# Two-layer experts of a transformer kernel: weights applied to outputs instead of inner units, router folded into the expert stage, expert weights all resident

### What is the reference?

```python
def _L2_ffn_ref(x, Wr, br, W1, b1, W2, b2):          # router in front, one expert for each token
    xf = x.reshape(-1, D)                             # 1024 tokens x 128
    logits = xf @ Wr.T + br                           # 8 experts
    expert_idx = jnp.argmax(logits, axis=-1)
    h = jax.nn.relu(jnp.einsum('td,efd->etf', xf, W1) + b1[:, None, :])    # 512 inner units
    y = jnp.einsum('etf,edf->etd', h, W2) + b2[:, None, :]
    return y[expert_idx, jnp.arange(xf.shape[0])]

def _L3_ffn_ref(x, router_w, router_b, w1, b1, w2, b2):   # top 2, capacity 160 tokens for each expert
    gates = jax.nn.softmax(x_flat @ router_w + router_b, axis=-1)
    _, topk_idx = jax.lax.top_k(gates, 2)
    expert_mask = jax.nn.one_hot(topk_idx, E, dtype=jnp.int32).sum(1)
    pos = jnp.cumsum(expert_mask, axis=0) - 1
    expert_mask = expert_mask * (pos < capacity)
    valid = expert_mask > 0
    ...
    h = jax.nn.gelu(jnp.einsum('ecd,edh->ech', buf, w1) + b1[:, None, :], approximate=False)
    out = jnp.einsum('ech,ehd->ecd', h, w2) + b2[:, None, :]
    ...
    y = jnp.einsum('ned,ne->nd', gathered, gates * valid)

x = x + _L2_ffn_ref(_L2_cond2_ref(x, ...), L2_ffn_Wr, ...)
...
x = x + _L3_ffn_ref(_L3_cond2_ref(x, ...), L3_ffn_router_w, ...)
```

### Which lines change?

`route` and `expert_mlps` are replaced by one stage, `routed_mlps`. The loads of all eight experts are issued at its start. The router's logits are computed with the router matrix as the stationary operand, transposed, and its remaining small steps run while the first experts' steps run; the factors go to DRAM and back from there. ScalarE writes `hid` directly, with no multiplication behind it. Each expert accumulates in banks of its own (two sets in turn), and VectorE turns its sum, with the output bias added, times `cb` into a part: 16 operations of 128x512 instead of 64. GpSimd adds the parts of experts 1 to 6 and VectorE the last. Loops on the engines are unrolled. In the diff, removed lines that the listing above shows are left out.

```diff
--- before.py
+++ after.py
@@ -1328,176 +1328,6 @@
-def route(nc, name, x_cols, w, C, cT, softmax=True, temper=1.0, group=None, bias=None, top=2, norm=None,
...
@@ -2118,130 +1948,207 @@
         columns_out(nc, name + "_o", hidT, I[pre + "W2"], X, I[pre + "b2"], K=FCH)
 
-def expert_mlps(nc, name, x_cols, w1, b1, w2, b2, func, cT, c_scratch, dst):
+def routed_mlps(nc, name, x_cols, I, router, w1, b1, w2, b2, func, top, capacity, c_scratch, dst, C, early=None):
 
     FCH = w1.shape[2] // P
...
+    PER = FCH * B
+    STEPS = E * PER
+    TURN = 13 if capacity else 7
     with Stage(nc, name) as st:
...
+        w1s = st.sb("w1", [P, E, FCH * P])
+        w2s = st.sb("w2", [P, E, FCH, D])
+        b1s = st.sb("b1", [P, E, FCH])
         b2s = st.sb("b2", [E, D])
...
+        b2T = st.sb("b2T", [P, E])
+        wr = st.sb("wr", [P, E])
+        br = st.sb("br", [E, 1])
+        lt = st.sb("lt", [E, TOK])
+        s, r, oh1, oh2 = (st.sb(x, [P, NT, E]) for x in ("s", "r", "oh1", "oh2"))
+        m1, m2, den, place = (st.sb(x, [P, NT]) for x in ("m1", "m2", "den", "place"))
+        cT = st.sb("cT", [E, TOK])
+        cb = st.sb("cb", [P, E, TOK])
         hid = st.sb("hid", [P, 4, N])
...
+        part = st.sb("part", [P, 4, N])
+        ps = st.ps("ps", [P, 8, N])
+        L, cnt, tot = (ps[:, 3, n * NT * E:(n + 1) * NT * E].rearrange("p (t e) -> p t e", e=E) for n in range(3))
+        loaded, lt_out, b2_out, b2_in, lt_in, logits, chain, shifted, expd, mask_ready, counted = (
+            st.sem(x) for x in ("loaded", "lt_out", "b2_out", "b2_in", "lt_in", "logits", "chain", "shifted", "expd",
+                                "mask_ready", "counted"))
+        w_ready, turned, turned_in, stored, h_out, h_in, downed, y_out, scaled, added = (
+            st.sem(x) for x in ("w_ready", "turned", "turned_in", "stored", "h_out", "h_in", "downed", "y_out",
+                                "scaled", "added"))
+        w_in = [st.sem(f"w_in{e}") for e in range(E)]
+        cb_in = [st.sem(f"cb_in{e}") for e in range(E)]
         block = st.block()
 
         def step(j):
...
+            return j // PER, j % PER // B, j % B
 
         @block.sync
         def _(sp):
+            sp.dma_start(wr[:, :], I[router[0]]).then_inc(loaded, 16)
+            sp.dma_start(br[:, :], column(I[router[1]], E)).then_inc(loaded, 16)
+            sp.dma_start(b2s[:, :], b2).then_inc(loaded, 16)
+            for e in range(E):
+                sp.dma_start(w1s[:, e, :], w1[e, :, :]).then_inc(w_in[e], 16)
+                sp.dma_start(b1s[:, e, :], b1[e, :, :]).then_inc(w_in[e], 16)
+                sp.dma_start(w2s[:, e, :, :], w2[e, :, :].rearrange("(c p) n -> p c n", p=P)).then_inc(w_in[e], 16)
+            if early is not None:
+                early(sp)
+            sp.wait_ge(turned_in, 2)
             sp.dma_start(c_scratch, cT[:, :]).then_inc(stored, 16)
...
             sp.wait_ge(stored, 16)
...
+            for e in range(E):
+                sp.dma_start(cb[:, e, :], row_to_all(c_scratch[e:e + 1, :], TOK)).then_inc(cb_in[e], 16)
 
         @block.tensor
         def _(pe):
...
+            def up(j):
+                e, f, h = step(j)
+                if j % PER == 0:
+                    pe.wait_ge(w_in[e], 48)
+                if j >= 3:
+                    pe.wait_ge(h_in, j - 2)
+                pe.matmul(ps[:, j % 3, :], w1s[:, e, f * P:(f + 1) * P], x_cols[:, h * N:(h + 1) * N], start=True,
+                          stop=True).then_inc(h_out, 1)
+
+            def down(j):
+                e, f, h = step(j)
+                pe.wait_ge(h_in, j + 1)
+                if f == 0:
+                    if e == 1:
+                        pe.wait_ge(b2_in, 1)
+                    if e >= 2:
+                        pe.wait_ge(scaled, (e - 2) * B + h + 1)
+                last = pe.matmul(ps[:, 4 + e % 2 * B + h, :], w2s[:, e, f, :], hid[:, j % 4, :], start=f == 0,
+                                 stop=f == FCH - 1, skip_group_check=True)
+                last.then_inc(y_out if f == FCH - 1 else downed, 1)
+
+            def turn(h):
+                for t in range(h * TPB, (h + 1) * TPB):
+                    last = pe.transpose(ps[0:E, 3, (t % TPB) * P:(t % TPB + 1) * P], r[:, t, :], C.ident[:, :])
+                last.then_inc(turned, 1)
+
+            keep_busy(pe, ps[:, 0, :], C, 10)
+            pe.wait_ge(loaded, 48)
             for h in range(B):
...
+                pe.matmul(ps[0:E, 3 + 4 * h, :], wr[:, :], x_cols[:, h * N:(h + 1) * N], start=True, stop=True)\
+                    .then_inc(lt_out, 1)
+            pe.transpose(ps[:, 6, 0:E], b2s[:, :], C.ident[0:E, 0:E]).then_inc(b2_out, 1)
+            up(0)
+            pe.wait_ge(lt_in, 2)
+            for t in range(NT):
+                last = pe.transpose(L[:, t, :], lt[:, t * P:(t + 1) * P], C.ident[0:E, 0:E])
+            last.then_inc(logits, 1)
+            up(1)
+            for j in range(2, STEPS):
+                if capacity and j == 8:
+                    pe.wait_ge(mask_ready, 1)
+                    pe.matmul(cnt, C.upto[:, :], oh2[:, :, :], start=True, stop=True)
+                    pe.matmul(tot, C.ones[:, :], oh2[:, :, :], start=True, stop=True).then_inc(counted, 1)
+                if j == TURN:
+                    pe.wait_ge(w_ready, 1)
+                    turn(0)
+                if j == TURN + 2:
+                    pe.wait_ge(turned_in, 1)
+                    turn(1)
+                up(j)
+                down(j - 2)
+            down(STEPS - 2)
+            down(STEPS - 1)
 
         @block.scalar
         def _(act):
+            if top == 2:
+                load_table(act, st, ACT.Exp, x_cols[:, 0:1])
+            act.wait_ge(loaded, 48)
+            act.wait_ge(lt_out, 2)
+            act.activation(lt[:, N:2 * N], ps[0:E, 7, :], ACT.Identity, bias=br[:, 0:1]).then_inc(lt_in, 1)
+            if top == 2:
+                act.wait_ge(shifted, 1)
+                act.activation(s[:, :, :], s[:, :, :], ACT.Exp).then_inc(expd, 1)
             load_table(act, st, func, x_cols[:, 0:1])
...
+            for j in range(STEPS):
+                e, f, h = step(j)
+                if j % PER == 0:
+                    act.wait_ge(w_in[e], 48)
+                act.wait_ge(h_out, j + 1)
+                if j >= 4:
+                    ends = (j - 4) // PER * B + max((j - 4) % PER - (PER - B) + 1, 0)
+                    act.wait_ge(downed, j - 3 - ends)
+                    if ends:
+                        act.wait_ge(y_out, ends)
+                act.activation(hid[:, j % 4, :], ps[:, j % 3, :], func, bias=b1s[:, e, f:f + 1]).then_inc(h_in, 1)
+
+        @block.gpsimd
+        def _(pool):
+            for e in range(1, E - 1):
+                for h in range(B):
+                    n = e * B + h
+                    pool.wait_ge(scaled, n + 1)
+                    if e >= 2:
+                        pool.wait_ge(added, n - 2 * B + 1)
+                    pool.tensor_tensor(dst[:, h * N:(h + 1) * N], dst[:, h * N:(h + 1) * N], part[:, n % 4, :], ALU.add)\
+                        .then_inc(added, 1)
 
         @block.vector
         def _(dve):
...
+            link = Chain(dve, chain)
+
+            def over(x):
+                return x[:, :].unsqueeze(2).to_broadcast([P, NT, E])
+
+            dve.wait_ge(loaded, 48)
+            dve.wait_ge(lt_out, 1)
+            dve.tensor_scalar(lt[:, 0:N], ps[0:E, 3, :], br[:, 0:1], None, ALU.add).then_inc(lt_in, 1)
+            dve.wait_ge(b2_out, 1)
+            dve.tensor_copy(b2T[:, :], ps[:, 6, 0:E]).then_inc(b2_in, 1)
+            dve.wait_ge(logits, 1)
+            link(dve.tensor_copy(s[:, :, :], L))
+            if top == 2:
+                link(dve.tensor_reduce(m1[:, :], s[:, :, :], AX.X, ALU.max))
+                dve.tensor_tensor(s[:, :, :], s[:, :, :], over(m1), ALU.subtract).then_inc(shifted, 1)
+                dve.wait_ge(expd, 1)
+                link(dve.tensor_reduce(den[:, :], s[:, :, :], AX.X, ALU.add))
+                link(dve.reciprocal(den[:, :], den[:, :]))
+                link(dve.tensor_tensor(s[:, :, :], s[:, :, :], over(den), ALU.mult))
+            first_maximum(link, dve, s[:, :, :], m1[:, :], oh1[:, :, :], place[:, :], C)
+            if top == 1:
+                dve.tensor_copy(r[:, :, :], oh1[:, :, :]).then_inc(w_ready, 1)
+            else:
+                link(dve.scalar_tensor_tensor(out=r[:, :, :], in0=oh1[:, :, :], scalar=-4.0, in1=s[:, :, :],
+                                              op0=ALU.mult, op1=ALU.add))
+                first_maximum(link, dve, r[:, :, :], m2[:, :], oh2[:, :, :], place[:, :], C)
+                dve.tensor_tensor(oh2[:, :, :], oh1[:, :, :], oh2[:, :, :], ALU.add).then_inc(mask_ready, 1)
+                dve.wait_ge(mask_ready, 1)
+                link(dve.tensor_tensor(r[:, :, :], s[:, :, :], oh2[:, :, :], ALU.mult))
+                dve.wait_ge(counted, 1)
+                link(dve.memset(s[:, 0, :], 0.0))
```

(152 more changed lines are left out.)

21 lines of the change are left out of this document (removed).

### What does the profiler show before the change?

The page is one execution under the profiler, slowest core; times in us unless marked ns, Lnnn a source line. Parts: engine busy times, 40 slices in busy tenths (PEclk is TensorE's granted clock), DMA queues, the critical chain, the costliest instruction groups (busy, mean ns, idle before and its releaser), DMA issues. The chain is left out here.

```text
span 2348.1 us, 34236 instructions
## 1 busy us (share of the span) xinstructions
PE 1970.4 (84%) x10759; PEld 1080.1 (46%) x10820; DVE 1270.1 (54%) x3455; ACT 984.8 (42%) x2474; POOL 656.8 (28%) x737
## 2 busy tenths in 40 slices
PE   3799889969999766998588779978878786899698
PEld 2455545544564333555346534435445352555443
DVE  4777547737755463774656444354434435776243
ACT  1566236616633312662124423334434343565133
POOL 0177100008723201771020020024224130574000
PEclk8899979989999987999799889989999998899799
DMA  2720020012300002210000012100000005000121
GB/s 57 186 54 1 5 73 1 1 48 85 95 3 1 21 3 65 82 55 9 20 19 2 3 54 72 36 7 11 6 15 0 16 10 150 32 1 1 38 69 48
DMA packets 86281, 85.53 MB, mean 36 GB/s; under 512 B 23570, under 2 KB 63155, under 8 KB 86131
## 3 DMA queue, kind: packets, MB, share of 16 engines
q1 hardware_dynamic: 86130, 83.70, 12.7%
HBM read 82.96 MB, written 16.42 MB: 42 GB/s over the span
## 5 line engine op out<-in xcount | busy, mean ns | idle before, releaser
L117 ACT ACT_TABLE_LOAD x40 | 51.3, 1283 | 237.9 <-PEq L90 237.8
L801 ACT ACTIVATE l0b_at_S<-l0b_at_S,l0b_at_nmax 128x513 f32<-128x513 f32 (+3 forms) x128 | 71.2, 557 | 54.4 <-DVE l0b_at_nmax L845 38.6
L801 ACT ACTIVATE l1b_at_S<-l1b_at_S,l1b_at_nmax 128x513 f32<-128x513 f32 (+3 forms) x128 | 71.2, 557 | 54.3 <-DVE l1b_at_nmax L845 39.6
L801 ACT ACTIVATE l0a_at_S<-l0a_at_S,l0a_at_nmax 128x512 f32<-128x512 f32 (+3 forms) x128 | 71.0, 555 | 48.5 <-DVE l0a_at_nmax L845 48.5
L801 ACT ACTIVATE l3b_at_S<-l3b_at_S,l3b_at_nmax 128x513 f32<-128x513 f32 (+3 forms) x128 | 71.1, 556 | 46.2 <-DVE l3b_at_nmax L845 30.3
L801 ACT ACTIVATE l0c_at_S<-l0c_at_S,l0c_at_nmax 128x513 f32<-128x513 f32 (+3 forms) x128 | 71.2, 557 | 45.1 <-DVE l0c_at_nmax L845 29.1
L845 DVE CUSTOM_DVE_ANT_0 l0b_at_S<-l0b_at_psS,l0b_at_S,l0b_nnull 128x512 f32<-128x512 f32 (+3 forms) x128 | 65.0, 546 | 45.4 <-PE l0b_at_psS L735 34.0
L845 DVE CUSTOM_DVE_ANT_0 l1b_at_S<-l1b_at_psS,l1b_at_S,l1b_nnull 128x512 f32<-128x512 f32 (+3 forms) x128 | 65.0, 546 | 45.3 <-PE l1b_at_psS L735 33.6
L677 POOL TENSOR_TENSOR l1b_at_S<-l1b_at_bias,mask_bk 128x1024 f32<-128x1024 f32 (+1 forms) x64 | 87.7, 1404 | 0.0
L677 POOL TENSOR_TENSOR l0c_at_S<-l0c_T,mask_bf 128x1024 f32<-128x1024 f32 (+1 forms) x64 | 87.7, 1403 | 0.0
L677 POOL TENSOR_TENSOR l0b_at_S<-l0b_at_bias,mask_bk 128x1024 f32<-128x1024 f32 (+1 forms) x64 | 87.7, 1404 | 0.0
(11 more groups left out here) (1121 smaller groups left out, 4972.5 us busy)
## 6 DMA issues: line engine op xcount, KB each, us to landing
bias_copies_l0c<-bias_table_l0c SPq DMA_DIRECT2D x1, 5112.0 KB, 26.4
bias_copies_l0a<-bias_table_l0a SPq DMA_DIRECT2D x1, 5112.0 KB, 28.3
bias_copies_l3b<-bias_table_l3b SPq DMA_DIRECT2D x1, 5112.0 KB, 27.2
l0c_T<-bias_copies_l0c SPq DMA_DIRECT2D x4, 1024.0 KB, 8.9
l0a_T<-bias_copies_l0a SPq DMA_DIRECT2D x4, 1024.0 KB, 8.4
l0b_at_bias<-in_fside_16xSxS SPq DMA_DIRECT2D x16, 256.0 KB, 3.6
l1b_at_bias<-in_fside_16xSxS SPq DMA_DIRECT2D x16, 256.0 KB, 3.6
l2f_x_w<-in_L_ffn_W SPq DMA_DIRECT2D x16, 256.0 KB, 3.0
```

The source lines that it names most:

```text
L117: act.activation(st.sb(f"table_{func.name}{n}", [P, 1])[:, :], x, func, scale=0.0)
L801: act.activation(x, x, ACT.Exp, bias=nmax[:, s % 2, qt, h:h + 1], scale=-1.0, accum_out=rsum[:, s % 2, qt, h:h + 1]).then_inc(probs, 1)
```

### How long did it take before?

| | |
|---|---|
| measured, median of 3 | 2347.35 us (2344.11 to 2347.87) |
| the profiled execution | 2349.86 us |
| its span in the trace | 2348.1 us |
| PE (TensorE matmul) busy | 1970.4 us, 84% |
| DVE (VectorE) busy | 1270.1 us, 54% |
| ACT (ScalarE) busy | 984.8 us, 42% |
| POOL (GpSimd) busy | 656.8 us, 28% |

### What did the forecast say?

TensorE was taken to bound both expert loops, with the time ahead of the first expert matmul on the path. Gains of 13 us (layer 2) and 21.5 us (layer 3), together 34.5, less about 1 for semaphores, gave 2314 us, range 2304 to 2325.

### Faster or slower?

The kernel now needs 1.7% less time.

The changed kernel takes 2309.42 us (median of 4, 2301.72 to 2310.52) against 2347.61 us (median of 4, 2344.11 to 2347.93) for the one before, a ratio of 0.9834 with a 95% interval of 0.981 to 0.9857. It is 38.2 us faster. The profiled execution has a span of 2308.7 us.

A forecast was written before the change was run, and what follows sets the result against it.

The forecast's parts named there:

- The steps stay bound by TensorE and the multiplications were hidden: Both expert loops: a step starts every 1.72 us on TensorE; removing VectorE's hidden multiplications should not shorten it.
- 13 us in layer 2, 21.5 us in layer 3: Net gains of the stages, with first up matmul 6 and 7 us after first load, instead of 19.7 and 31.9 us.
- What the loop gets and gives: Loops: 3 us gained; layer 2 pays transposes 2 us, tail 1.7 us; layer 3 pays 3.5 us, Gelu 2 us, factors 1 us.
- Semaphores, about 1 us: Between stages: more semaphores to clear, costing about 1 us of the 34.5 us gain.
- The total of 2314 us: Whole kernel: 2314 us, range 2304 to 2325 us; faster 0.94, within 0.2% 0.03, slower 0.03.
- The way to the other side: New stage: TensorE pauses, its clock stays low long after; 20 us extra per stage, ending at 2354 us; slower 0.03.

### Why was the prediction right?

The main cause: the change took the time ahead of the first expert matmul off the path, and hardly anything else. TensorE now starts the experts' steps 5.7 us after the first load in layer 2 and 6.8 us in layer 3, instead of 19.7 and 31.9 us. The router's small steps on VectorE and the factors' way to DRAM and back run beside the first experts. With that overlap undone and all other parts of the change kept, only the order of the loads adapted to it, the kernel took 2340.92 us, 31.5 us more than the changed kernel's 2309.42 us, where the whole gain is 38.2 us.

A part of that time was neither router nor DRAM. In layer 3 the kernel before ran about 30 filler matmuls on TensorE, meant to bridge a pause, and they lasted beyond it: the router's result was ready at 2208.7 us and its transposes started at 2215.35 us, behind the last filler. These 6.7 us are in the 21.6 us that layer 3 gained. No run shortens the fillers alone, so whether a smaller number would have won them without the overlap is not shown. They did not keep the clock up either: in the last 4.7 us ahead of the first expert matmul and in its first six records (5.47 us) the granted clock was 0.50 and 0.51.

Layer by layer, in stage lengths of the profiled executions, going from the kernel before to the changed one over two kernels of the new structure, in which the first expert matmul waits for router and factors, or for the router alone:

| step | layer 2 | layer 3 |
|---|---|---|
| before | 133.6 us | 146.6 us |
| new structure, router and factors still ahead of the experts | -2.9 | -1.9 |
| factors' way through DRAM hidden | -8.0 | -7.9 |
| router's result no longer waited for | -2.8 | -11.9 |
| after | 119.9 us | 124.9 us |

The last step is a difference of two terms. In layer 3 the first expert matmul comes 17.1 us earlier, 5.7 us of which are fillers, and the loop is 5.3 us longer for the router's work, the table load and the wait for factors inside it. In layer 2 it comes 4.5 us earlier for a loop that is 1.7 us longer.

The points of the prediction:

- **The steps stay bound by TensorE and the multiplications were hidden.** Right. With the 128 multiplications left out of the kernel before, it took 2342.67 us, 0.18% less, and the two stages shrank by 1.4 us together. From the kernel before to the changed one TensorE's busy time did not move (1970.4 to 1969.1 us), and the 59.6 us of busy time that VectorE was relieved of bought next to nothing by themselves. Moving the product is of use in another way: a product on outputs can wait for a factor that is still on its way, a product on inner units cannot, since the down matmul follows at once.
- **13 us in layer 2, 21.5 us in layer 3.** Measured 13.7 and 21.6 us. The first matmul was forecast 6 and 7 us after the first load and came after 5.7 and 6.8 us. The time ahead of it in the kernel before was put down to the router and the factors' way alone; that 6.7 us of layer 3's were fillers was not seen. It changed nothing in the sum, since they went too.
- **What the loop gets and gives.** The prediction had restarts and slow first matmuls go, and router work, a table load, a wait for factors and a longer tail come in. From the first up matmul to the stage's end layer 3 went from 114.4 to 117.9 us, as the sum of its terms had it (3 us off, 6.5 us on). The two new waits are in the trace: TensorE waits 1.30 us for the first activation behind the Gelu table (forecast 2 us) and 1.36 us for the first weighting (forecast 1 us). Layer 2's loop went from 113.6 to 113.9 us, where the terms gave 0.7 us more. The tail from TensorE's last matmul to the end of the stage grew by 1.4 and 1.7 us (forecast 1.7 us).
- **Semaphores, about 1 us.** The size is borne out. From the first instruction of the stage behind the experts to that of the stage after it, layer 2 takes 2.87 us instead of 2.25 us and layer 3 takes 2.94 us instead of 2.20 us, 1.4 us together (in layer 3 with eight transposes that took 1.94 us instead of 1.06 us). In the five other kernels with the new stage it is 2.84 to 3.13 us, and in the kernel before without multiplications 2.25 and 2.20 us as before. That it is the clearing of semaphores (37 in the new stage, 8 in the expert stage before) was only argued; no run isolates it.
- **The total of 2314 us.** Measured 2309.42 us, inside the range but 4.6 us lower. The two stages give 35.3 us where 34.5 was forecast before the semaphores' term; the rest of the difference is not in them. The other stages together took 2067.9 us in the profiled execution before and 2063.9 us after, and in six further kernels they took 2060.9 to 2069.2 us. A difference of 4 us there can't be put down to the change, so how near the total came to the forecast is in part chance. The stage lengths are the better test.
- **The way to the other side**, a low clock after pauses in the new stage, did not happen. The granted clock was 1.00 through the loops of both layers. It is a real risk of such a stage all the same: where experts' loads were queued behind all factors, TensorE waited 5.82 us and the granted clock of the next 6 us was 0.61.

Of the other parts named in the change, the sums on GpSimd are worth nothing: with them on VectorE the kernel took 2309.85 us. Loading all weights at the start is worth nothing that can be told either, as long as each expert's load keeps its place among the others: with the loads held back, each until the expert two before was through, and issued between the factors' loads, the kernel took 2311.93 us. Early loads do make the order safe. With the held loads issued behind eight loads of factors of 512 KB each (and the sums on VectorE) the kernel took 2321.08 us, as expert 2's weights needed 10.0 us to arrive instead of the 4.2 us median of the changed kernel. The Trainium skill, "DMA: Bandwidth & Descriptors", section "Queues, rings and completion order", says that each DMA engine consumes the descriptors of an issuing engine's row in ring order. That trace agrees: the factors were issued first, the DMA engines were busy at 0.95 and 359 GB/s while TensorE waited, and the weights behind them landed last.

The factors' way through DRAM costs 8 us a layer; 5 us had been expected ahead of the runs. In layer 2 waiting takes 5.8 us of it, and 2.2 us come afterwards, since the six matmul records behind the idle time took 5.08 us at a granted clock of 0.55 instead of 2.84 us. In layer 3 it is 6.1 and 1.8 us.

### What carries over to other kernels?

When the work that bounds a stage cannot start before a small serial computation and its round trip through DRAM, look for the latest point at which the result is needed, and move the product with it there; the gain is the wait, not the operations that the move saves. Count the slow matmuls after an idle stretch of TensorE as part of the wait's price. Where filler matmuls bridge a pause of TensorE, compare the time at which the awaited result is ready with the time at which the last filler ends. With one DMA queue, put urgent weights ahead of bulky loads that are needed later, and check single-run differences of a few microseconds against how much untouched stages vary.

### What did the runs show of the hardware that was not expected?

- Unchanged stages differ between executions by whole microseconds: the first attention part of layer 0 took 244.5 us in two of the eight profiled executions and 246.2 to 246.9 us in the others, and the one behind it 198.3 us in the same two and 193.8 to 194.6 us in the others. In the first of them the mean granted clock was 0.95 in the two shorter executions and 0.93 to 0.94 in the others. In the second it was 0.91 in both of the longer executions and in five of the six others, so the mean clock doesn't account for the difference there, and its cause is open.
- A 256 KB load of weights behind 4 MB of queued factors landed after 10.0 us, against a median of 4.2 us in the changed kernel.
